# Scatters of sorted rows on GpSimd: one in flight instead of two

**Profiler page.** The page is one execution under the profiler, slowest core; times in us unless marked ns, Lnnn a source line. Parts: engine busy times, 40 slices in busy tenths (PEclk is TensorE's granted clock), DMA queues, the critical chain, the costliest instruction groups (busy, mean ns, idle before and its releaser), DMA issues.

```text
span 644.5 us, 13525 instructions
## 1 busy us (share of the span) xinstructions
PE 506.0 (79%) x4058; PEld 453.3 (70%) x4058; DVE 331.0 (51%) x1220; ACT 275.2 (43%) x892; POOL 266.9 (41%) x288
## 2 busy tenths in 40 slices
PE   3994399999799990028788788968799899299994
PEld 2994298899799990015666666656699799289994
DVE  2457555466466650014666756686275655045552
ACT  1320045345354540016778657754344444135451
POOL 1156655555444446400000027045654455555444
PEclk9999999799899995556999878887599989679998
DMA  9913455665766621290000001031466565366640
GB/s 238 354 53 128 142 203 196 201 215 217 208 222 225 217 83 39 54 238 2 1 1 3 2 14 57 2 114 44 152 213 207 185 224 183 137 198 219 215 166 25
DMA packets 72933, 90.21 MB, mean 140 GB/s; under 512 B 11261, under 2 KB 49410, under 8 KB 72736
## 3 DMA queue, kind: packets, MB, share of 16 engines
q1 hardware_dynamic: 63504, 71.23, 33.6%
q0 software_dynamic: 8640, 17.52, 8.4%
q10 hardware_dynamic: 720, 0.60, 0.4%
HBM read 23.81 MB, written 19.62 MB: 67 GB/s over the span
## 4 chain that ended last, share of the span: by engine, by line
PE 52%; ACT 12%; DMA 10%; DVE 10%; issue 8%; SPq 3%; POOL 3%; POOLq 0%; ACTq 0%; DVEq 0%
PE bank L979 20%; PE bank L992 17%; PE bank L945 5%; DMA sorted_rows<-x_sb,rows 4%; PE bank L935 3%; PE bank L967 2%; ACT k_by_head L504 2%; DMA out_x<-y_rows,tile_rows 2%; ACT probs L511 2%; ACT q_by_class L501 2%; SPq L388 2%; ACT qkv L485 2%; ACT probsT L493 2%; PE bank L1034 2%; PE bank L1049 2%
## 5 line engine op out<-in xcount | busy, mean ns | idle before, releaser
L420 POOL DMA_INDIRECT sorted_rows<-x_sb,rows x128 | 123.3, 963 | 240.6 <-DVE rows L665 168.7
L464 ACT ACTIVATE hT<-bank,stage_w 128x128 f32<-128x128 f32 x426 | 125.3, 365 | 167.9 <-PE bank L979 164.7
L979 PE MATMUL bank<-xT,stage_w 128*128 128x128 f32 x1136 | 167.7, 293 | 2.9 <-ACT xT L456 2.2
L979 PEld LDWEIGHTS bank<-xT,stage_w 128*128 128x128 f32 x1136 | 145.5, 200 | 24.7 <-issue 24.6
L992 PE MATMUL bank<-w_sb,hT 128*128 x1136 | 157.8, 284 | 0.1
L992 PEld LDWEIGHTS bank<-w_sb,hT 128*128 128x128 f32 x1136 | 145.0, 200 | 0.8 <-issue 0.6
L428 POOL DMA_INDIRECT x<-y_rows,tile_rows x71 | 70.3, 990 | 68.8 <-DMA x<-y_rows,tile_rows 33.9
L428 POOL DMA_INDIRECT out_x<-y_rows,tile_rows x71 | 70.3, 990 | 63.5 <-DMA out_x<-y_rows,tile_rows 31.4
L746 DVE TENSOR_SCALAR hT<-bank,stage_w 128x128 f32<-128x128 f32 x142 | 49.8, 350 | 76.4 <-PE bank L979 75.3
L763 DVE SCALAR_TENSOR_TENSOR y_rows<-bank,residual 128x128 f32<-128x128 f32 x142 | 41.4, 291 | 59.7 <-PE bank L992 58.3
L935 PE MATMUL bank<-cst,x_sb 128*128 128x128 f32 x192 | 40.8, 352 | 31.9 <-DMA x_sb<-x 31.9
(11 more groups left out here) (95 smaller groups left out, 445.3 us busy)
## 6 DMA issues: line engine op xcount, KB each, us to landing
stage_w<-w_pack SPq DMA_DIRECT2D x142, 322.0 KB, 2.6
tile_rows<-sorted_rows SPq DMA_DIRECT2D x142, 68.0 KB, 2.2
x_sb<-x SPq DMA_DIRECT2D x16, 268.0 KB, 5.5
x_sb<-in_x SPq DMA_DIRECT2D x16, 256.0 KB, 5.3
w_pack<-in_w SPq DMA_DIRECT2D x1, 2048.0 KB, 9.6
w_sb<-in_w SPq DMA_DIRECT2D x1, 2048.0 KB, 12.1
sorted_rows<-x_sb,rows POOLq DMA_INDIRECT x128
sorted_rows<-filler SPq DMA_DIRECT2D x17, 68.0 KB, 9.3
```

What stands on the lines that cost most here:

```text
L420: pool.indirect_dma_start(out=sorted_rows, out_offset=bass.IndirectOffsetOnAxis(ap=rows[k][:, t:t + 1], axis=0), in_=x_sb[:, groups[k][0] ...
L464: last = nc.scalar.activation(hT[:, n % 2, c, :], bank[n % 2][:, c * P:(c + 1) * P], ACT.Relu, bias=bias)
L979: last = nc.tensor.matmul(mine, stage_w[:, w, c * P:(c + 1) * P], xT[:, n % 2, :], start=True, stop=True)
```

**Starting point.**

| | before |
|---|---|
| median of 3 runs | 646.08 us (644.19 to 783.08) |
| the profiled execution | 646.27 us, span 644.5 us |
| PE / PEld busy | 506.0 us (79%) / 453.3 us (70%) |
| DVE busy | 331.0 us (51%) |
| ACT busy | 275.2 us (43%) |
| POOL (GpSimd) busy | 266.9 us (41%) |
| row scatters, L420 | 128, 123.3 us busy |
| output scatters, L428 | 142, 140.6 us busy |
| granted TensorE clock, mean | 0.89 |

**Task.**

```python
def ffn(x, gate_w, gate_b, w1, b1, w2, b2):        # 8 experts, hidden 512
    logits = xf @ gate_w.T + gate_b
    top1 = jnp.argmax(logits, axis=-1)
    for e in range(n_experts):
        h = jax.nn.relu(xf @ w1[e].T + b1[e])
        y = h @ w2[e].T + b2[e]
        out = out + jnp.where((top1 == e)[:, None], y, 0)

x = x + 0.5 * ffn(layernorm(x), ...)
x = x + attention(layernorm(x), ...)     # 16 heads of 8, strided queries and keys, segments of 256
x = x + 0.5 * ffn(layernorm(x), ...)
```

**Change tried.** A row scatter whose predecessor in GpSimd's order is also a row scatter waits until that one has landed; so far it waited only for the one before the last. Row scatters behind an output, and the outputs, wait as before.

```diff
--- before.py
+++ after.py
@@ -417,6 +417,9 @@
                         pool.wait_ge(routed, phase_no[k] + 1)
                     if q >= 2:
                         pool.wait_ge(landed[q % 2], 16 * (q // 2))
+                    if q >= 1 and pool_order[q - 1][0] == "rows":
+
+                        pool.wait_ge(landed[(q - 1) % 2], 16 * ((q - 1) // 2 + 1))
                     pool.indirect_dma_start(
                         out=sorted_rows, out_offset=bass.IndirectOffsetOnAxis(ap=rows[k][:, t:t + 1], axis=0),
                         in_=x_sb[:, groups[k][0] * R + t, :], in_offset=None).then_inc(landed[q % 2], 16)
```

**Outcome.** The edit cost 20.3% of the run time.

The changed kernel takes 774.88 us (770.52 to 777.16) against 644.95 us before, a ratio of 1.203 (95% interval 1.198 to 1.209): 129.9 us slower. The forecast was 748 us with a range of 718 to 774, so the time lies just above the range. Medians are over all executions and ratios over the fast ones alone, so a ratio is not quite the quotient of its two medians. Each kernel is compared with the executions of the kernel before that ran beside it: 644.95 us here, 641.69 us for the experiments.

What follows compares the result with a forecast made beforehand. The prediction took GpSimd's queue of indirect writes to bound the kernel where the change acts. It summed 646 + 60 (first layer) + 42 (second layer) = 748 us, 8 times in 10 between 718 and 774.

Steps and rivals of the forecast that it cites:

- The price of a step: GpSimd's row scatters: one waiting for its direct predecessor steps at about 3.1 us instead of 1.27 to 1.62.
- The forecast of 152 us for the first layer's 48 steps: First layer's serial row scatters: 48 x 3.1 + 3 us for the slow first landing, 152 instead of 77.6 us, +74.
- its 149 us for the second layer: Second layer's three groups of 16 scatters run end to end at 3.1 us, from 380.5 to 529 instead of 477.
- the delay would reach the end: GpSimd's queue sets the first layer's end; the second layer's delay reaches the end nearly whole, +42 us.
- what is given back behind the serial stretch: 87 first-layer writes take 148 us, not 161.7, giving back 14; the second layer's 12 outputs take 17, not 26.
- The reason given for the first layer: First layer's 87 later writes: with a larger backlog they wait less for VectorE, some 1.7 us each.
- +60: First layer's net delay: +74 us from the serial scatters, less 14 given back by the writes behind them.
- +42: Second layer's net delay: first late scatter moves from 503 to about 547 us, and this reaches the end nearly whole.

**Why the prediction was wrong.**

**The main cause.** A row scatter that waits for its direct predecessor takes a step of 3.04 us (2.26 us from one start to its landing, 0.77 us until GpSimd starts the next) instead of 1.27 us unhindered and 1.62 us on average with two in flight. 95 of the 270 indirect writes wait so. It lengthens the early row scatters of the first layer from 77.6 to 155.0 us and those of the second from 94.4 to 151.1 us, 134.2 us together, of a measured slowdown of 129.9 us. With the added waits on landings already seen, the kernel took 642.39 us against 641.69 us, so the added instruction is free by itself, and the price is to wait for a landing that has not come. With the wait in the first layer alone it took 718.31 us, +76.6 us.

Part of that price is not the landing. Where a scatter has the new wait alone, it starts 0.27 us behind the landing (35.22 to 35.49 us in the changed kernel, and three steps of the run with four writes in flight); where it has the older wait as well, 0.77 us. By this difference of 0.50 us, 94 scatters give an estimate of 47 us of the slowdown that come from adding the wait beside the old one instead of putting it in its place. No run tried that.

**The price of a step was right, in part by luck.** The forecast took 3.1 us from a pair of writes at the quiet end of the first layer: start at 254.44 us, and at 257.56 us the start of the write that waits for its landing. Measured: 3.04 us in most steps, 155.0 / 48 = 3.23 us on average in the first layer with the slow first landing (6.42 us to the next start) and some slower steps while TensorE works on tiles. The forecast of 152 us for the first layer's 48 steps missed by 3 us; its 149 us for the second layer, up to the first output, by 3.4 us, with one serial step too many in it (48 for 47). The luck is in the choice of the pair. It is of output scatters, which wait for their result and for a landing, and they start 0.82 us behind the landing. The row scatters of the same trace, with their one wait, start 0.27 us behind it (541.53 to 541.80 us), which would have given a step of 2.53 us. The changed kernel's row scatters came near the outputs only because they have two waits. The Trainium skill, "DMA: Bandwidth & Descriptors", section "Anatomy of one DMA — SWDGE (gpsimd) path", puts the cost of one such DMA at about 2.0 us plus its bytes over 436 GB/s, most of it the receipt of the write. For the 68 KB of a scatter that is an estimate of 2.16 us; the trace, with 2.26 us from start to landing, agrees within 0.1 us. How much of it is the receipt no run here shows.

**That the delay would reach the end was right.** The first layer's last output comes 74.0 us later (342.08 for 268.07 us), and the second layer's first scatter 73.7 us later. GpSimd's queue does end that layer: TensorE was through with its tiles at 317 us, 25 us before the last output, and in the run with four writes in flight behind the serial scatters, where TensorE was through at 317 us too, the last output started at 318.58 us. TensorE itself comes 75 us later than before (242 us), since it waits for the same rows. Waits behind tiles that are already staged are not hidden either: with the wait in the third phase alone, whose rows are needed only by the 17th tile on, TensorE stood 38.54 us before that tile (2.61 us before), and the kernel took 705.55 us.

**The step that failed: what is given back behind the serial stretch.** The forecast let the queue of outputs and late rows catch up: 14 us in the first layer (the writes behind the serial stretch in 148 us instead of 161.7) and 10 in the second (the 12 outputs in 18 us instead of 26.2, and 2 behind them). Measured: 3.7 us in the first layer (158.0 us). In the second it was 7.4 us from the first output on (160.3 us instead of 167.7), 2.5 of them in the 12 outputs (23.7 us), although the 4.81 us that the first late scatter had waited for its routing were gone. The reason given for the first layer was that with a backlog the writes wait less for VectorE's results. The profile of before does put idle time of the output scatters down to VectorE (releaser: us, times):

```profile
  DVE y_rows L763: 18.2, 17
  DVE y_rows L771: 17.9, 15
```

That reading was the mistake. In the profile after, with a far greater backlog, this idle time is no less:

```profile
  DVE y_rows L766: 20.1, 18
  DVE y_rows L774: 20.0, 15
```

Here are an output scatter so labelled, a line of what VectorE did for all outputs from 115 to 195 us (count; ns min/median/max, first and last start), and the window in which nothing but GpSimd ran (window, its length; PE, PEld, DVE, ACT, POOL busy; granted clock, DMA share, GB/s):

```profile
185.36 1.00 POOL L431 DMA_INDIRECT x<-y_rows,tile_rows  x1 [0.30 <-issue]
186.99 0.96 POOL L423 DMA_INDIRECT sorted_rows<-x_sb,rows  x1 [0.63 <-DMA sorted_rows<-x_sb,rows]
188.66 0.99 POOL L431 DMA_INDIRECT x<-y_rows,tile_rows  x1 [0.71 <-DVE y_rows L774]
```

```profile
L774 DVE BATCH_NORM_STATS2 y_rows<-y_rows x16: 279/288/290, 119.6 to 194.3; 128x6 f32<-128x128 f32 x16
```

```profile
150.00:185.00 35.00, 0.00 (x0) 0.00 (x0) 0.00 (x0) 0.00 (x0) 11.44 (x12) 0.54 0.07 22
```

The write at 188.66 us is the layer's second output. Of the sixteen results in VectorE's line, thirteen were made before 150 us, in the 35 us from there VectorE did nothing, and the other three start at 188.23, 190.75 and 194.33 us; yet the 0.71 us in front of the write is put down to `y_rows`. The write waits for two things, its tile and the landing of the write before the last. Its tile had long been there, so the landing is left. VectorE is named because the result of 188.23 us, which belongs to a later tile, was ready within those 0.71 us. Even the last early row scatter of the second layer (605.32 us) has `y_rows` as its releaser (2.09 us), and a row scatter does not wait for that at all. A change of depth shows what the wait is: with four writes in flight and the row scatters still serial, the late rows and outputs of the first layer stepped at 1.32 us, the 12 outputs of the second layer took 16.9 us, about the 18 that the forecast had given them, and the kernel took 727.37 us.

**The sum.** Over the profiled executions the first layer came to +73.7 us instead of +60 (3.4 us of the difference in the serial steps, 10.3 in what was not given back), the second to +48.7 us instead of +42 (4.2 in the serial steps, +56.2 to the first output instead of +52, and 2.6 in what was not given back). That is 20.4 of the 27.9 us by which the slowdown was forecast too small (102 for 129.9): 12.9 by the step that failed, the rest by serial steps somewhat longer than 3.1 us. The other 7.5 us arise between the profiled executions and the medians: after, the profiled one lies 6.2 us below its median, before 1.3 above. Where they arise no trace here shows, and they stay open.

**And the range.** Without any catching up the forecast's own terms give 646 + 74 + 52 = 772 us. The upper end, 774 us, had room for that and for nothing beside it, such as serial steps a little longer than forecast.

**What to carry to other kernels.**

With indirect writes on GpSimd, count the landings in flight: with one the step was 3.04 us; with two it was 1.27 us for row scatters at best, 1.56 us for output scatters in a quiet stretch (a pair every 3.12 us) and 1.84 us for the mixed queue beside the tiles' traffic; with four 1.3 us, near the 1.26 us that a write and the shortest gap behind it take (0.96 + 0.30). In this kernel the queue behind the delay stepped at its landings and gave back 3.7 of 77.4 us in the first layer, so the delay went to the end nearly whole. A serial chain that cannot be avoided may be cheaper with the new wait in place of the old one than beside it: the step was 2.52 to 2.54 us where a scatter had one wait and 3.04 us where it had two. That this would hold over a whole kernel was not tried. Before crediting a backlog with the removal of a wait, ask whether the named engine had been done for long: where an instruction waits for two things, the name beside its idle time can be the wrong one.

**What the runs showed of the hardware.**

How soon GpSimd starts an indirect write behind the landing that it waits for depended on what else it waits for. A row scatter with that one wait started 0.27 us behind the landing (35.22 to 35.49 us in the changed kernel, 541.53 to 541.80 us in the kernel before). A row scatter with the new wait beside the older one started 0.77 us behind it (0.02 + 0.02 + 0.73), and an output scatter, which also waits for its result, 0.82 us (256.74 to 257.56 us before). Where all waits had long been met the gap behind the previous write was 0.30 us, with one wait or with two. So the step of a serial chain grew by 0.50 us with the second wait; why, no run here tells.

The first scatter of the program took 6.15 us to its landing (29.07 to 35.22 us), against 2.26 us for the next, and 6.05 to 7.28 us in the experiments; why, no run here tells.
